# Layer 3's values for two batches at once, in rounded products, and the last weights rounded later

## What was changed

For layer 3 and batches 4 to 15, V of two batches (128 context rows) is computed together, in four banks of 128 rows by 512 columns: two halves of the heads, each in two banks for the even and the odd heads. Each bank is three products of rounded operands instead of the two 32-bit products by 64 keys: low keys by high N, high keys by low N, high by high. An even step does one bank ahead of the turns and one behind its output; step 6 does four (one ahead, three behind). ScalarE copies each bank in two pieces of 64 rows, as the batches of the pair lie one above the other in it. V gets room for two pairs. ScalarE makes the high parts (keys, two halves of N) in steps 0, 1, 2, VectorE the low parts in steps 1, 2, 3. Step 28 has no values to compute. GpSimd rounds the feed-forward weights in steps 22 to 30 instead of 19 to 27.

```diff
+PAIRED_FROM = 2
+HIGH_AT, LOW_AT = {0: (0,), 1: (1,), 2: (2,)}, {1: (0,), 2: (1,), 3: (2,)}
...
+def pair_banks(l, t):
+
+    if l != 3 or not isinstance(t, int) or t % 2 or not PAIRED_FROM <= t // 4 + 1 < BATCHES // 2 or t < 4 * PAIRED_FROM - 2:
+        return []
+    halves = (0, 1) if t == 4 * PAIRED_FROM - 2 else (t % 4 // 2,)
+    return [(t // 4 + 1, half, e) for half in halves for e in range(2)]
...
# GpSimd
-                    if a.l == 3 and 19 <= t < 28:
-                        round_weights(t - 19)
+                    if a.l == 3 and 22 <= t < 31:
+                        round_weights(t - 22)
...
# ScalarE
+                    def paired(bank):
+                        pair, half, e = bank
+                        done(act, s.v_done, a.fill0 + 4 * pair + 2 * half + e)
+                        if half == 0 and e == 0:
+                            done(act, s.out_done, a.tile0 + 4 * pair - 5)
+                        for n in range(2):
+                            ins = act.activation(V_pairs[64 * e:64 * e + 64, (pair + 1) % 2, n, BANK * half:BANK * half + BANK],
+                                                 GV[64 * n:64 * n + 64, :], ACT.Copy)
+                        ins.then_inc(s.v_evac, 1)
...
+                        if banks:
+                            paired(banks[k])
+                            return
...
+                    if len(banks) == 4:
+                        paired(banks[2])
+                        paired(banks[3])
+                    if a.l == 3 and t in HIGH_AT:
+                        for n in HIGH_AT[t]:
+                            high, _, src = parts3[n]
...
+                            act.activation(high, src, ACT.Copy).then_inc(s.high_made, 1)
...
# VectorE
+                            high, low, src = parts3[n]
+                            dve.wait_ge(s.high_made, 2 * SLOTS + n + 1)
+                            dve.tensor_tensor(low, src, high.bitcast(F32), ALU.subtract).then_inc(s.low_made, 1)
...
# TensorE
+                    def paired(bank):
+                        pair, half, e = bank
+                        if half == 0 and e == 0:
+                            pe.wait_ge(s.low_made, 2 * SLOTS + 3)
+                        if banks[0] == bank:
+                            done(pe, s.g_evac, a.gfill0 + a.halves * min(2 * i + r // 2 + 2, BATCHES - 1) + a.halves - 1)
+                        done(pe, s.v_evac, a.fill0 + 4 * pair + 2 * half + e - 1)
+                        out = GV[:, :].rearrange("p (c d) -> p c d", d=D)
+                        at = slice(group_at(3, pair) * P, group_at(3, pair) * P + P)
+                        high, low = (v[0:DC + 1, 8 * half:8 * half + 8, :].rearrange("p (c e) d -> p e c d", e=2)[:, e, :, :] for v in (N_high, N_low))
+                        mm(out, keys_low[0:DC + 1, at], high, stop=False)
+                        mm(out, keys_high[0:DC + 1, at], low, start=False, stop=False)
+                        mm(out, keys_high[0:DC + 1, at], high, start=False).then_inc(s.v_done, 1)
...
-                        fill(a.halves - 1)
+                        if not banks:
+                            fill(a.halves - 1)
                         if is_tile(t):
                             output()
+                        for bank in banks[1:]:
+                            paired(bank)
```

More of the change, by code:

```diff
@@ L143, in group_at, with by_batch @@
     return tile(l, 4 * g) // 4 if l > 1 else g
+def pair_banks(l, t):
[3 more added lines that the diff above has]
+    return [(t // 4 + 1, half, e) for half in halves for e in range(2)]
+def by_batch(l, b):
+    return l != 3 or b < 2 * PAIRED_FROM
 class Signals:
@@ L246, in __init__ @@
         self.rowsT_done = sem("rowsT_done")
-        self.rows_high = sem("rows_high")
-        self.rows_low = sem("rows_low")
+        self.high_made = sem("high_made")
+        self.low_made = sem("low_made")
         self.weights_copied = sem("weights_copied")
@@ L385, in flamingo_program @@
         V = arena[:, 8192:10240].rearrange("p (n c) -> p n c", n=2)
+        V_pairs = arena[:, 8192:12288].rearrange("p (q b c) -> p q b c", q=2, b=2)
         wq_in = arena[:, 10240:11264]
@@ L543, in flamingo_program @@
         slot_w = sb("slot_w", [P, 2, 4, P], F32R)
+        N_high, N_low = (w[:, 0:16 * D].rearrange("p (h d) -> p h d", d=D) for w in (w_high, w_low))
+        keys_high, keys_low = (v.rearrange("p a t -> p (a t)") for v in (xh, xl))
+        parts3 = [(keys_high[0:DC + 1, :], keys_low[0:DC + 1, :], ctxT[0:DC + 1, :])] + [
+            tuple(v[0:DC + 1, 8 * k:8 * k + 8, :].rearrange("p h d -> p (h d)") for v in (N_high, N_low, N)) for k in range(2)]
         ffn_tiles = {1: 8, 2: 10}
@@ L1057, in step @@
                         act.activation(rk.rearrange("p t e -> p (t e)"), OX[:, 3 * P + 8:3 * P + 72], ACT.Copy).then_inc(s.rank_evac, 1)
+                    banks = pair_banks(a.l, t)
+                    def paired(bank):
[7 more added lines that the diff above has]
+                        ins.then_inc(s.v_evac, 1)
                     def filled(k):
+                        if banks:
+                            paired(banks[k])
+                            return
                         if r % 2 == 1:
@@ L1075, in filled @@
                         b = 2 * i + (r + 2) // 2
-                        if not is_batch(b):
+                        if not is_batch(b) or not by_batch(a.l, b):
                             return
@@ L1105, in step @@
                         route_exponential(a.l, t)
+                    if len(banks) == 4:
[4 more added lines that the diff above has]
+                            high, _, src = parts3[n]
+                            act.wait_ge(s.gu_done, k_end)
+                            act.wait_ge(s.n_evac, a.mn0 + 2)
+                            act.wait_ge(s.add_row_made, 6)
+                            act.activation(high, src, ACT.Copy).then_inc(s.high_made, 1)
                     if a.l == 3 and t == TILES:
@@ L1169, in high @@
                     done(act, s.slot_gu, J - 2)
-                    act.activation(xs_high[:, j % 2, :], turn_bank(j), ACT.Copy).then_inc(s.rows_high, 1)
+                    act.activation(xs_high[:, j % 2, :], turn_bank(j), ACT.Copy).then_inc(s.high_made, 1)
                 last_route_exponential(l)
@@ L1410, in step @@
                         first_norm()
+                    if a.l == 3 and t in LOW_AT:
+                        for n in LOW_AT[t]:
+                            high, low, src = parts3[n]
+                            dve.wait_ge(s.high_made, 2 * SLOTS + n + 1)
+                            dve.tensor_tensor(low, src, high.bitcast(F32), ALU.subtract).then_inc(s.low_made, 1)
                 return step
@@ L1900, in low @@
                     J = SLOTS * (l - 1) + j
-                    dve.wait_ge(s.rows_high, J + 1)
-                    dve.tensor_tensor(xs_low[:, j % 2, :], turn_bank(j), xs_high[:, j % 2, :].bitcast(F32), ALU.subtract).then_inc(s.rows_low, 1)
+                    dve.wait_ge(s.high_made, J + 1)
+                    dve.tensor_tensor(xs_low[:, j % 2, :], turn_bank(j), xs_high[:, j % 2, :].bitcast(F32), ALU.subtract).then_inc(s.low_made, 1)
                 def slot_product(j):
@@ L2280, in fill @@
                             if k == 0:
-                                done(pe, s.v_evac, a.fill0 + a.halves * (2 * i + (r + 3) // 2) - 1)
+                                ahead = a.l == 3 and t > 4 * PAIRED_FROM - 2
+                                done(pe, s.v_evac, a.fill0 + a.halves * (2 * i + (r + 3) // 2 + ahead) - 1)
                                 if isinstance(t, int) and t == FIRST + 2:
@@ L2316, in output @@
                         vb = 2 * i + r // 2
-                        pe.wait_ge(s.v_evac, a.fill0 + a.halves * vb + a.halves)
+                        if a.l < 3 or by_batch(a.l, vb):
+                            values = V[:, (r // 2) % 2, :]
+                            pe.wait_ge(s.v_evac, a.fill0 + a.halves * vb + a.halves)
+                        else:
+                            values = V_pairs[:, (i + 1) % 2, r // 2, :]
+                            pe.wait_ge(s.v_evac, a.fill0 + 4 * i + 4)
                         if is_tile(t + 3):
@@ L2331, in output @@
                                 done(pe, s.turned_evac, a.half0 + a.halves * t + c // 4)
-                            ins = mm(OX[:, 2 * P:3 * P], pT[:, r % 2, P * c:P * c + P], V[:, (r // 2) % 2, P * c:P * c + P],
+                            ins = mm(OX[:, 2 * P:3 * P], pT[:, r % 2, P * c:P * c + P], values[:, P * c:P * c + P],
                                      start=(c == 0), stop=(c == a.C - 1))
@@ L2496, in turn_rows @@
                     pe.wait_ge(s.rows_loaded[J % X_RING], 16 * (J // X_RING + 1))
-                    done(pe, s.rows_low, J - 2)
+                    done(pe, s.low_made, J - 2)
                     for q in range(2):
@@ L2503, in slot_gate_up @@
                     J = slots0 + j
```

(2 more changed lines are left out.)

## What the kernel has to compute

```python
xn = layernorm(x) * ln_gamma + ln_beta
q = xn @ Wq
k, v = split(context @ Wkv, 2)
dots = where(mask, einsum('bhnd,bhmd->bhnm', q, k) * DIM_HEAD ** -0.5, -inf)
attn = softmax(dots)
out = einsum('bhnm,bhmd->bhnd', attn, v).reshape(B, T, INNER) @ Wo + bo
```

```python
scale = max(abs(w), axis=1, keepdims=True) / 127
w = clip(round(w / scale), -128, 127) * scale
```

## The kernel as it stood

| what | us |
| --- | --- |
| time, median of 3 (1144.75 to 1145.28) | 1145.2 |
| the profiled execution | 1146.26 |
| its span | 1144.5 |
| busy in the span: TensorE / VectorE / ScalarE / GpSimd | 1048.6 / 885.4 / 593.1 / 628.8 |
| layer 3, start of the scores of steps 14, 15 and 16 in the chain of waits | 961.90, 968.76, 975.11 |
| the same for step 19 and for step 24 | 995.17 and 1029.89 |

### Its profile

How to read it: one execution, slowest core, us unless ns; L and a number is a source line. 1 busy time by engine, 2 the same in 40 slices (tenths; PEclk the granted TensorE clock), 3 DMA queues, 4 the chain that set the end, 5 groups by cost and what they waited for, 6 DMA issues and landing times. The chain is left out here.

```text
span 1144.5 us, 23633 instructions
## 1 busy us (share of the span) xinstructions
PE 1048.6 (92%) x7372; PEld 760.3 (66%) x7372; DVE 885.4 (77%) x2332; ACT 593.1 (52%) x1234; POOL 628.8 (55%) x942
## 2 busy tenths in 40 slices
PE   7999977999998899999999998999999999999754
PEld 5666565566666679957777776678985767766623
DVE  3888856899998668677778887666766888878597
ACT  3555532666554235455555553234526666766476
POOL 2445545543255655278767767862406777787310
PEclk8999988899998799999999999999999999999985
DMA  8997020000000026500000000114600000000002
GB/s 218 389 400 305 1 84 1 1 2 2 2 28 25 31 72 162 153 17 22 22 20 19 24 22 25 33 39 109 160 10 19 20 21 22 19 16 1 1 0 74
DMA packets 71555, 74.16 MB, mean 65 GB/s; under 512 B 9866, under 2 KB 57492, under 8 KB 71316
## 3 DMA queue, kind: packets, MB, share of 16 engines
q1 hardware_dynamic: 65300, 60.13, 16.5%
q0 software_dynamic: 6144, 12.64, 3.8%
HBM read 26.97 MB, written 45.78 MB: 64 GB/s over the span
## 5 line engine op out<-in xcount | busy, mean ns | idle before, releaser
L1312 DVE TENSOR_REDUCE nmax<-S 128x16 f32<-128x1024 f32 (+1 forms) x128 | 139.3, 1088 | 77.9 <-PE S L2064 50.5
L813 POOL TENSOR_TENSOR arena<-arena,zinv 128x1024 f32<-128x1024 f32 (+1 forms) x96 | 154.9, 1614 | 63.3 <-DVE zinv L1406 62.7
L2064 PEld LDWEIGHTS OX<-arena,pT 128*128 128x128 f32 x1280 | 150.8, 192 | 45.5 <-issue 44.8
L2064 PE MATMUL OX<-arena,pT 128*128 128x128 f32 x1280 | 165.5, 281 | 5.2 <-ACT pT L1010 5.2
L1010 ACT ACTIVATE pT<-PT 128x512 f32<-128x512 f32 x224 | 123.7, 596 | 59.0 <-PE PT L2165 58.3
L1372 DVE TENSOR_TENSOR arena<-S,nmax 128x1024 f32<-128x1024 f32 (+1 forms) x128 | 135.9, 1062 | 0.3 <-PE PT L2165 0.3
L2165 PE MATMUL PT<-ident,arena 128*128 128x128 f32 x896 | 125.4, 281 | 8.6 <-POOL arena L813 8.3
L2165 PEld LDWEIGHTS PT<-ident,arena 128*128 128x128 f32 x896 | 102.7, 144 | 40.8 <-POOL arena L813 30.9
L1024 ACT ACTIVATE arena<-arena 128x1024 f32<-128x1024 f32 (+1 forms) x128 | 120.9, 945 | 16.1 <-DVE arena L1372 15.0
L756 POOL TENSOR_TENSOR inverse<-moments,eps 128x2 f32<-128x2 f32 (+1 forms) x111 | 21.8, 197 | 189.6 <-DVE moments L1367 136.3
L764 POOL TENSOR_TENSOR inverse<-inverse,neg_half 128x2 f32<-128x2 f32 (+1 forms) x148 | 99.0, 669 | 11.8 <-POOL inverse L756 0.2
(11 more groups left out here) (392 smaller groups left out, 2422.9 us busy)
## 6 DMA issues: line engine op xcount, KB each, us to landing
x_sorted<-q_in SPq DMA_DIRECT2D x37, 387.0 KB, 5.1
y_sorted<-q_in SPq DMA_DIRECT2D x37, 384.0 KB, 4.8
arena<-x_sorted SPq DMA_DIRECT2D x62, 129.0 KB, 2.5
y_sorted<-arena SPq DMA_DIRECT2D x62, 128.0 KB, 2.1
x<-in_x SPq DMA_DIRECT2D x4, 512.0 KB, 7.2
out<-x SPq DMA_DIRECT2D x8, 256.0 KB, 2.3
moe_flat<-y_sorted,pos POOLq DMA_INDIRECT x96, 2.6
moe_flat<-in_L_gate_up_T SPq DMA_DIRECT2D x1, 1280.0 KB, 7.9
```

What stands on the lines that cost most here:

```text
L813: pool.tensor_tensor(pr, pr, z, ALU.mult).then_inc(s.probs_done, 1)
L1312: dve.tensor_reduce(nmax[:, p, 0:H], S[p][:, 0:W].rearrange("p (h k) -> p h k", h=H), AX.X, ALU.max, negate=True).then_inc(s.max_done, 1)
L2064: return pe.matmul(out, lhsT, rhs, start=start, stop=stop)
```

## Measured

The kernel now needs 1.6% more time.

The changed kernel took 1162.99 us (median of 4 runs, 1162.26 to 1165.72), the kernel before 1145.24 us in the same comparison. The ratio is 1.0158, 95% interval 1.0135 to 1.0181: 17.8 us slower. The profiled executions have spans of 1160.5 and 1144.5 us, 16.0 us apart.

The account below looks back on a forecast made before the run. TensorE was taken to set layer 3's pace, with waits for ScalarE's copies added: pairs 9, step 6 5, input rounding 0.7, less 1.9 and 1, given as about +11 us. Forecast 1156 us, range 1148 to 1161.

Parts of the forecast that it names:

- TensorE sets the pace in layer 3: Layer 3's attention, up to step 19: the chain of waits runs on TensorE alone; an even step needs 0.5 us less.
- TensorE would be at the output early: Even step: TensorE is at the output by 3.6 us, waits until 4.5, ends the last bank at 7.2 instead of 6.86.
- The late bank's copies would hold up the second half of G in the odd step: Odd step: late copies make its second score bank wait about 0.5 us; a pair costs some 0.9 more, ten pairs 9.
- Step 6, with three banks in a row: Step 6: each bank waits behind the copies of the one before, costing 5 us together with step 7.
- VectorE's part in rounding the inputs: Rounding the inputs of the values' products at VectorE adds 0.7 us.
- The later rounding of the weights: Steps 19 to 23: without GpSimd's rounding beside the gathers they take 32.8 instead of 34.7 us, 1.9 us back.
- Step 28, which has no values left: Step 28: having no values left to compute gives back 1 us.
- The rival that the prediction named: ScalarE's copies stay hidden, TensorE's 6 us and the rounding's 1.9 are won, ending near 1138 us; faster given 0.10.

## Review

### Why the kernel became slower, and why the prediction gave too little

The main cause is an order of work between two engines. In an even step TensorE had a half of the values to compute between the turns and the output, and ScalarE copied the turned probabilities meanwhile. The change moves the second bank of values behind the output and asks for two copies of each bank. So TensorE reaches the output early and waits 1.12 us for ScalarE. The late bank's two copies then hold up ScalarE's copy of G's first half in the odd step, so that TensorE waits 0.65 us more before G's second half. A pair of steps takes 14.45 instead of 13.21 us, though TensorE's work in it fell from 13.21 to 12.67 us.

With only the bank put back between turns and output, the pair took 12.91 us and the kernel 1144.0 us, against 1143.8 for the kernel before in the same comparison. With only one copy for each bank (half of the values left out) it was 12.86 and 1142.4 us. With one 32-bit product in place of a bank's three rounded ones, the order and the copies kept, the kernel took 1165.7 us, so the rounded products are not the cause.

The prediction said 1156 us, range 1148 to 1161; measured were 1163.0. Its steps:

- TensorE sets the pace in layer 3, and the change takes about 0.5 us of its work from an even step. Right: the pair lost 0.54 us of busy time, and a bank took 0.71 us where 0.75 was estimated.
- TensorE would be at the output early, start it 4.5 us into the even step and end the step at 7.2. Right: 4.53 and 7.27 us.
- The late bank's copies would hold up the second half of G in the odd step (the prediction calls it the second score bank) by 0.5 us, a pair would cost 0.9 us more, ten pairs 9 us. This is the step that failed: the mechanism was right, the term too small. The wait was 0.65 us, and the eight matmuls behind it took 1.16 us instead of 0.97, so the odd step grew by 0.83 us and not by 0.5; the even step grew by 0.41, where 0.34 was forecast. A pair cost 1.24 us, nine pairs 11.1, the tenth 1.7, and the ten together 12.8 us instead of 9. For two copies in the even step it had allowed 1.2 us, which they took; it does not say how it came to the 0.5 us of the odd one, so what was left out of it stays open.
- Step 6, with three banks in a row, would cost 5 us with step 7. It was 5.7.
- VectorE's part in rounding the inputs would cost 0.7 us. Steps 1 to 5 became 0.5 us longer.
- The later rounding of the weights would give back 1.9 us in steps 19 to 23. It did, 1.96 us where it was the only change. But a second step failed here: the prediction counted the gain where the rounding left, and put its price where it arrived at nothing, without a reason. In the last steps the three rounding operations stand between the scaling of the last two tiles. From step 29's scores to the last output the changed kernel took 1.3 us more, and with the rounding moved alone the stretch from step 24 to the last output grew by 1.36 us. In time, that move alone was no different from before (ratio 1.0001, 0.9984 to 1.0019).
- Step 28, which has no values left, would give back 1 us. It gave back 1.9 (7.20 to 5.27 us).

By these terms the prediction's sum is 9 + 5 + 0.7 - 1.9 - 1 = 11.8, given as about 11 us. The traces have 12.8 + 5.7 + 0.5 - 1.9 - 1.9 + 1.3, less 0.3 ahead of layer 3's step 1 and 0.1 behind its last output, which makes the 16.0 us between the spans, but for rounding. The pairs are 3.8 us of what was missing, the price of the moved rounding 1.3 and step 6 0.7; the larger gain of step 28 hid 0.9 of it, which was luck.

The rival that the prediction named, copies hidden and all of TensorE's saving won, is what the kernels with the bank put back and with one copy a bank come near to for a pair (12.9 us), but not for the layer. From step 6's scores to the end of the program, the kernel with the bank put back took 234.7 us and the one before 235.4, since steps 6 and 7 still took 16.7 instead of 13.2 us.

Two copies of 64 rows by 512 columns, one after the other, held ScalarE for 1.19 to 1.20 us, and one of 128 rows for 0.60. The Trainium skill, "ScalarE: Activation LUTs", What ACT_TABLE_LOAD costs, gives an ACTIVATE on a tile of 128 rows and N columns as a fixed part plus 0.833 ns for each column. The trace has the same time for half the rows: 64 rows by 512 took 0.59 us on average and 128 rows by 512 took 0.60, so two half copies cost at least twice a whole one. The same section says that back-to-back ACTIVATEs overlap by about 93 ns. The copies of the turned probabilities, of 128 rows, do (two in 1.08 us), the copies of 64 rows don't, and the measurement decides.

### What to carry to other kernels

Before moving a piece of work out from between two steps of the engine that sets the pace, ask what another engine did in its shadow; the piece may be what hides a copy. An engine that is busy for 10.25 of 14.44 us, as ScalarE was here, can still be the cause: what counted was the place of the copies in its queue, not its load. And work moved away from a crowded stretch has a price where it arrives, above all in a pipeline's last steps, where the chain has little beside it to hide behind.

### What the runs showed of the hardware

On ScalarE, what follows a copy of 64 rows started without overlap. The second copy out of the same bank started 0.60 us after the first, and the work behind it 0.62 us after it: the turned copy out of another bank in even steps, the exponential from SBUF where the bank came late. Behind a copy of 128 rows by 512 out of the same bank, in the kernel with one copy a bank, the same two started after 0.49 us. The start of that copy and of the turned copies:

```profile
962.95 0.60 ACT L1085 ACTIVATE arena<-GV 128x512 f32<-128x512 f32 x1 [0.24 <-PE GV L2111]
963.45 1.08 ACT L1029 ACTIVATE pT<-PT 128x512 f32<-128x512 f32 x2
```

So the shared bank alone is not the reason. In these runs a bank in two pieces occupied ScalarE's queue for 1.22 us and in one piece for 0.49. Why the 64 rows stop the overlap was not tried.

GpSimd's scaling took longer beside a subtraction of VectorE with both inputs in SBUF: 2.74 us beside each of the three subtractions, 1.89 in the steps next to them. The subtraction, and the scaling that it held up, in the timeline of the changed kernel, while TensorE was in step 2:

```profile
882.33 1.16 DVE L1459 TENSOR_TENSOR xl<-ctxT,xh 97x1024 fp32r<-97x1024 f32 x1
882.50 2.74 POOL L832 TENSOR_TENSOR arena<-arena,zinv 128x1024 f32<-128x1024 f32 x1 [0.60 <-DVE zinv L1450]
```

It started 0.17 us after a subtraction of 1.16 us and took 0.85 us longer, most of what was left of it (0.99). The Trainium skill, "SBUF — State Buffer", SBUF: two separate sides, says that a VectorE instruction with two SBUF inputs and a GpSimd one that reads SBUF take a pair of ports as an exclusive lock, so that the later one waits. The trace agrees within 0.14 us. The chain of waits of steps 1 to 5 runs through two of these scalings, where it lay on TensorE alone before; that they make up the 0.5 us of these steps was not tried apart.

With the single copy a bank, TensorE's granted clock fell to 0.50 (1.2 GHz) behind step 6. Windows of that kernel:

```profile
905.00:913.00 8.00, 6.24 (x37) 4.54 (x36) 5.45 (x14) 3.23 (x6) 6.52 (x8) 1.00 0.07 18
...
914.00:915.00 1.00, 1.00 (x2) 0.34 (x1) 0.00 (x0) 1.00 (x2) 0.00 (x0) 0.50 0.23 66
```

Step 6's waits had left TensorE busy for 6.24 of 8 us before the fall, and the scores behind it took 3.18 instead of 1.72 us. The kernel with one 32-bit product a bank had the same fall, after 3.43 busy of 6 us (915 to 921), and its scores took 3.04 us:

```profile
921.00:923.00 2.00, 2.00 (x4) 0.69 (x3) 0.00 (x0) 1.44 (x3) 0.00 (x0) 0.50 0.00 0
```

In the changed kernel, with 2.43 busy of 5 us (916 to 921) in the same place, the clock stayed at 1.00. In the last steps of the layer it fell in three kernels (the bank put back, one copy a bank, only the weights' rounding moved) and stayed at 1.00 in the other three. Why it fell in some and not in the others is open.

Ahead of the paired steps, too, the profiled executions differ: the kernel with the bank put back has a span of 1138.8 us, 5.7 below the one before, but only 0.7 of it lies behind the start of step 6's scores. Such differences are to be read from the stretch, not from the span.
